# A serial tridiagonalization step with its scalars reordered and TensorE filler matmuls in its gaps

## The diff under test

From step 128 on TensorE multiplies a bfloat16 tile by itself into an unused PSUM bank at three places of each step; FILL gives the columns of the three pieces for each number of live chunks. In steps 130, 256 and 384 the third piece has 8192 columns. The results of these matmuls are not read. In the step itself the power is -1/2 instead of 1/2, and the scalars of the reflector come from another set of formulas; the vector v is formed on VectorE instead of GpSimd or ScalarE; with one live chunk two multiply and reduce pairs become single instructions; with two and one, the product y is formed before the root arrives and `zp` is formed on ScalarE from a GpSimd product. With three and four live chunks 6 or 8 of the matrix products are issued ahead of the matmul PS1. The pair w is formed behind the second half of the correlation. PSE and the turned vectors get other PSUM places.

```diff
+    FILL = {4: (0, 0, 0), 3: (1024, 1024, 768), 2: (1280, 1024, 640), 1: (1280, 768, 640)}
+    OPEN, OPENINGS = 8192, (130, 256, 384)
...
+        AHEAD = {4: 8, 3: 6, 2: 0, 1: 0}
...
+            def fill(columns):
+                for at in range(0, columns, N):
+                    w = min(N, columns - at)
+                    nc.tensor.matmul(vwp[:, 0:w], filler[:, 0:P], filler[:, 0:w], start=True, stop=True, skip_group_check=True)
...
+                ahead = AHEAD[C - c0]
+                if ahead:
+                    products_may_start()
+                    multiply(products[:ahead])
                 pe.wait_ge(parts_ready, k + 1)
                 nc.tensor.matmul(PS1[:, lo:hi], m.ones[:], parts[:, lo:hi], start=True, stop=True).then_inc(sums_ready, 1)
...
+                multiply(products[ahead:]).then_inc(ax_ready, 1)
...
+                fill(FILL[C - c0][0])
                 update(b, j, c0, 0)
                 pe.wait_ge(corner_ready, k + 1)
                 pe.wait_ge(dots_ready, k + 1)
                 nc.tensor.matmul(PS2[:, :, T1 * c0:], m.ones[:], P2[:, :, c0:, :].rearrange("p i c t -> p i (c t)"),
                                  start=True, stop=True).then_inc(pv_ready, 1)
+                fill(FILL[C - c0][1])
                 update(b, j, c0, 1)
...
                     nc.tensor.matmul(sides(PSE), m.ident[:, r:r + 1].broadcast_to([P, P]), sides(XV[:, cr, 0:2 * RIGHT]),
                                      start=True, stop=True).then_inc(rows_ready, 1)
+                fill(OPEN if k in OPENINGS else FILL[C - c0][2])
...
-                g.tensor_tensor(root[:], TT[:, k, 4:5], halves[:], ALU.pow).then_inc(root_done, 1)
+                g.tensor_tensor(root[:], TT[:, k, 7:8], minus_half[:], ALU.pow).then_inc(root_done, 1)
...
-                if C - c0 > 2:
-                    do.reach(es_done)
-                    g.tensor_tensor(XV[:, c0:, vslot(k)], XV[:, c0:, XS], es[:, c0:], ALU.add).then_inc(v_ready, 1)
...
+                if n == 1:
+                    v.tensor_tensor_reduce(tmpe[:, C - 1, lo:hi], WV[:, C - 1, lo:hi], PSE[:, lo:hi], 1.0, 0.0, ALU.mult,
+                                           ALU.add, CX[:, 0, C - 1:C]).then_inc(ce_ready, 1)
+                    return
...
+                lead_done = do.send(v.tensor_scalar(lead[:].bitcast(I32), lead_sum.bitcast(I32), 2 ** 31 - 1, None,
+                                                    ALU.bitwise_and))
...
+                den_done = do.send(v.scalar_tensor_tensor(den[:], size, root[:], lead[:], ALU.mult, ALU.add))
...
+                v.tensor_tensor(TT[:, k, 0:1], size, q, ALU.mult).then_inc(s_ready, 1)
...
+                inv_done = do.send(v.reciprocal(inv, den[:]))
+                dve.wait_ge(s_ready, k + 1)
+                v.scalar_tensor_tensor(XV[:, c0:C, vslot(k)], XV[:, c0:C, ES], TT[:, k, 0:1], XV[:, c0:C, XS], ALU.mult,
+                                       ALU.add).then_inc(v_ready, 1)
...
-                do.send(v.tensor_tensor(TT[:, k, 0:1], TT[:, k, 3:4], TT[:, k, 5:6], ALU.add))
-                t_done = do.send(v.scalar_tensor_tensor(TT[:, k, 1:3], TT[:, k, 3:4].broadcast_to([P, 2]), TT[:, k, 5:6],
-                                                        TT[:, k, 3:5], ALU.add, ALU.mult))
...
+                xt_done = do.send(v.scalar_tensor_tensor(xt[:, c0:C], xm[:, c0:C], inv, root[:].broadcast_to([P, n]),
+                                                         ALU.mult, ALU.mult))
+                v.scalar_tensor_tensor(minus_tau, root[:], -1.0, inv, ALU.mult, ALU.mult).then_inc(scalars_ready, 1)
```

More of the change, by code:

```diff
@@ L211, in tridiagonalize @@
         P2 = sb("P2", 3, C, T1)
-        scr = sb("scr", 2, 2, C * T1)
-        root, c2, p1, h, halves, ntau = (sb(n, 1) for n in ("root", "c2", "p1", "h", "halves", "ntau"))
-        xm, ax, y, zp, es, a, sa, gt = (sb(n, C) for n in "xm ax y zp es a sa gt".split())
+        scr = sb("scr", 2, 3, C * T1)
+        root, mv, hq, h, den, lead, minus_half = (sb(n, 1) for n in "root mv hq h den lead minus_half".split())
+        xm, xt, ax, y, ym, zp, a, sa, gt = (sb(n, C) for n in "xm xt ax y ym zp a sa gt".split())
         cols = sb("cols", 2, C, LAG)
-        EE = sb("EE", N, 4)
+        EE = sb("EE", N, 2)
+        filler = sb("filler", N, dt=BF)
         vwT = ctx.enter_context(nc.sbuf_tensor("h_vwT", [2 * LAG, 2, N], F32))
-        TT = m.urow[:].rearrange("p l n -> p (l n)")[:, 0:6 * N].rearrange("p (k t) -> p k t", t=6)
+        TT = m.urow[:].rearrange("p l n -> p (l n)").rearrange("p (k t) -> p k t", t=9)
         spare = m.x[:].rearrange("p b c f -> p (b c f)")
@@ L257, in region @@
             return (RIGHT, RIGHT + used) if blk % 2 else (ES - used, ES)
+        NARROW = N - 2 * P
+        narrow = lambda k: k - NARROW + 1
+        AHEAD = {4: 8, 3: 6, 2: 0, 1: 0}
         def col_of(k):
@@ L313, in _, with multiply, products_may_start @@
                 c0, (lo, hi) = first(k), span(k)
+                products = [(r, c, i) for r in range(c0, C) for c in range(c0, C) for i in range(3)]
+                def multiply(some):
+                    for r, c, i in some:
+                        t = nc.tensor.matmul(AX4[:, r, :], splits[version(k) % 2][i][:, c, r * P:(r + 1) * P],
+                                             XVb[:, c, 2 * XS + 1::68], start=(c == c0 and i == 0), stop=(c == C - 1 and i == 2))
+                    return t
+                def products_may_start():
+                    if j == switch(b):
+                        pe.wait_ge(split_done, C + OUTERS[b])
+                    pe.wait_ge(x_ready, k + 1)
+                    pe.wait_ge(e_ready, k + 1)
+                ahead = AHEAD[C - c0]
+                if ahead:
+                    products_may_start()
+                    multiply(products[:ahead])
                 pe.wait_ge(parts_ready, k + 1)
                 nc.tensor.matmul(PS1[:, lo:hi], m.ones[:], parts[:, lo:hi], start=True, stop=True).then_inc(sums_ready, 1)
[L316 to L325, removed]
+                if not ahead:
+                    products_may_start()
+                multiply(products[ahead:]).then_inc(ax_ready, 1)
                 if b and j == 1:
-                    pe.wait_ge(vT_taken, b)
-                    pe.wait_ge(wT_taken, b)
+                    pe.wait_ge(turned_taken, 2 * b)
                     if first(k - 2) < c0:
                         add(c0 - 1, b, (c0 - 1) * P, c0 * P)
+                fill(FILL[C - c0][0])
                 update(b, j, c0, 0)
@@ L371, in _ @@
                 pool.wait_ge(sums_copied, k + 1)
-                g.tensor_tensor(root[:], TT[:, k, 4:5], halves[:], ALU.pow).then_inc(root_done, 1)
+                g.tensor_tensor(root[:], TT[:, k, 7:8], minus_half[:], ALU.pow).then_inc(root_done, 1)
                 pool.wait_ge(ce_ready, k + 1)
-                a_done = do.send(g.tensor_tensor(a[:, c0:], CX[:, 0, c0:], col_of(k)[:, c0:], ALU.add))
+                do(g.tensor_tensor(a[:, c0:], CX[:, 0, c0:], col_of(k)[:, c0:], ALU.add))
                 wide = [P, C - c0]
+                if k >= NARROW:
+                    pool.wait_ge(y_ready, k + 2)
+                    g.tensor_tensor(ym[:, c0:], y[:, c0:], column(m.below, k + 1)[:, c0:], ALU.mult).then_inc(ym_ready, 1)
                 pool.wait_ge(s_ready, k + 1)
-                if C - c0 > 2:
[L378 to L381, removed]
-                    do.reach(es_done)
-                    g.tensor_tensor(XV[:, c0:, vslot(k)], XV[:, c0:, XS], es[:, c0:], ALU.add).then_inc(v_ready, 1)
-                do.reach(sa_done)
+                do(g.tensor_tensor(sa[:, c0:], a[:, c0:], TT[:, k, 0:1].broadcast_to(wide), ALU.mult))
                 pool.wait_ge(y_ready, k + 2)
@@ L407, in take_vw @@
                 K = 2 * min(LAG, STEPS - (blk - 1) * LAG)
[L408 to L411, removed]
+                act.wait_ge(turned_ready, 2 * blk - 1)
+                copy(vwT[0:K, 0, c0 * P:], turned(0, K)[:, c0 * P:]).then_inc(turned_taken, 1)
+                act.wait_ge(turned_ready, 2 * blk)
+                copy(vwT[0:K, 1, c0 * P:], turned(1, K)[:, c0 * P:]).then_inc(turned_taken, 1)
             for k in range(STEPS):
@@ L429, in _ @@
                         copy(cols[:, b % 2, c0:, 0:w], A[:, c0:, s0:s0 + w]).then_inc(cols_ready, 1)
[L430 to L435, removed]
+                act.wait_ge(q_ready, k + 1)
+                copy(TT[:, k, 5:6], TT[:, k, 3:4], scale=2.0)
+                nc.scalar.activation(TT[:, k, 6:7], TT[:, k, 3:4], ACT.Square).then_inc(weights_ready, 1)
+                if k >= NARROW:
+                    act.wait_ge(ym_ready, narrow(k))
+                    copy(zp[:, c0:], ym[:, c0:], scale=TT[:, k, 3:4]).then_inc(zp_ready, 1)
                 act.wait_ge(scalars_ready, k + 1)
-                copy(ntau[:], EE[:, k, 1:2], scale=-1.0).then_inc(ntau_ready, 1)
                 act.wait_ge(v_ready, k + 1)
@@ L448, in _ @@
                 copy(m.lap[:, c, c * P:(c + 1) * P], A[:, c, c * P:(c + 1) * P])
```

(54 more changed lines are left out.)

109 lines of the change are left out of this document (46 added, 63 removed).

## The program it belongs to

```python
d_inv_sqrt = jnp.where(deg > 0, jax.lax.rsqrt(deg), 0.0)
L = jnp.diag(deg) - A
L_norm = d_inv_sqrt[:, None] * L * d_inv_sqrt[None, :]
_, U = jnp.linalg.eigh(L_norm)
agg = jnp.einsum('mn,bnd->bmd', U.T, features)
h = jax.nn.relu(agg @ W1 + b1)
out = h @ W2 + b2
return jnp.einsum('nm,bmd->bnd', U, out)
```

## Baseline

| what | value |
|---|---|
| time, median of 3 runs (lowest to highest) | 3954.08 us (3952.24 to 3954.78) |
| span of the profiled execution | 3953.5 us |
| TensorE matmuls busy | 2806.0 us (71%), 20425 instructions |
| VectorE busy | 3100.6 us (78%), 18007 instructions |
| ScalarE busy | 893.8 us (23%), 3824 instructions |
| GpSimd busy | 1241.9 us (31%), 5223 instructions |
| matmul PS1 (line 315), 1020 instructions | 315.4 us, 399 ns each |
| matmul PSE (line 342), 1018 instructions | 337.5 us, 435 ns each |
| matmul PS2 (line 334), 1020 instructions | 315.3 us, 404 ns each |
| matrix products (line 323), 11514 instructions | 388.4 us, 169 ns each |
| GpSimd power (line 372), 510 instructions | 277.1 us, 543 ns each |

### Profiler output for the unedited kernel

The page is one execution under the profiler, slowest core; times in us unless marked ns, Lnnn a source line. Parts: engine busy times, 40 slices in busy tenths (PEclk is TensorE's granted clock), DMA queues, the critical chain, the costliest instruction groups (busy, mean ns, idle before and its releaser), DMA issues. The chain is left out here.

```text
span 3953.5 us, 75752 instructions
## 1 busy us (share of the span) xinstructions
PE 2806.0 (71%) x20425; PEld 2040.5 (52%) x20425; DVE 3100.6 (78%) x18007; ACT 893.8 (23%) x3824; POOL 1241.9 (31%) x5223
## 2 busy tenths in 40 slices
PE   5787787777776666665564658879799264669995
PEld 4666666666655545444444544545455143557533
DVE  7888888888888888888887888899899738973363
ACT  1222222222223333333331010111011002324303
POOL 3545555555555555555553111110000000001001
PEclk6555555555555555555555578989899677889967
DMA  1000000000000000000002000000000000000001
GB/s 63 2 2 2 2 2 2 2 2 2 2 2 2 1 1 2 1 1 1 1 1 91 1 1 1 1 1 1 0 1 1 0 0 0 0 0 1 1 0 43
DMA packets 23023, 23.89 MB, mean 6 GB/s; under 512 B 3024, under 2 KB 21328, under 8 KB 22096
## 3 DMA queue, kind: packets, MB, share of 16 engines
q1 hardware_dynamic: 22608, 19.17, 1.5%
HBM read 14.97 MB, written 4.19 MB: 5 GB/s over the span
## 5 line engine op out<-in xcount | busy, mean ns | idle before, releaser
L334 PE MATMUL h_sums<-h_P,ones 128*128 128x60 f32 (+3 forms) x1020 | 315.3, 404 | 244.8 <-DVE h_P L520 166.1
L342 PE MATMUL h_axp<-h_XV,ident 128*128 128x64 f32 x1018 | 337.5, 435 | 183.6 <-POOL h_XV L386 183.6
L804 PE MATMUL d_acc<-d_h,U 128*128 128x512 f32 x1024 | 464.2, 596 | 0.0
L315 PE MATMUL h_sums<-h_parts,ones 128*128 128x19 f32 (+2 forms) x1020 | 315.4, 399 | 189.0 <-DVE h_parts L473 167.4
L334 PEld LDWEIGHTS h_sums<-h_P,ones 128*128 128x128 f32 x1020 | 254.9, 310 | 305.4 <-issue 305.4
L323 PE MATMUL h_axp<-h_XV,x 128*128 128x4 bf16 x11514 | 388.4, 169 | 15.7 <-DVE h_CX L484 15.0
L315 PEld LDWEIGHTS h_sums<-h_parts,ones 128*128 128x128 f32 x1020 | 256.6, 312 | 274.8 <-DVE h_parts L473 234.9
L372 POOL TENSOR_TENSOR h_root<-urow,h_halves 128x1 f32<-128x1 f32 x510 | 277.1, 543 | 383.7 <-DVE urow L525 383.7
L342 PEld LDWEIGHTS h_axp<-h_XV,ident 128*128 128x128 f32 x1018 | 254.8, 311 | 266.4 <-DVE h_y L558 217.4
L323 PEld LDWEIGHTS h_axp<-h_XV,x 128*128 128x128 bf16 x11514 | 362.4, 105 | 32.7 <-DVE h_CX L484 23.7
L393 ACT ACTIVATE h_ntau<-h_EE 128x1 f32<-128x1 f32 x510 | 101.4, 199 | 846.1 <-DVE h_EE L556 838.2
(11 more groups left out here) (562 smaller groups left out, 6883.9 us busy)
## 6 DMA issues: line engine op xcount, KB each, us to landing
cut<-in_c_cut SPq DMA_DIRECT2D x1, 4608.0 KB, 14.3
x<-in_x SPq DMA_DIRECT2D x16, 256.0 KB, 4.5
out<-x SPq DMA_DIRECT2D x16, 256.0 KB, 2.2
adj<-in_adj SPq DMA_DIRECT2D x1, 1024.0 KB, 5.1
below<-in_c_below SPq DMA_DIRECT2D x1, 1024.0 KB, 7.4
neps<-in_c_neps SPq DMA_DIRECT2D x1, 1024.0 KB, 8.5
UT<-in_c_ramp SPq DMA_DIRECT2D x1, 1024.0 KB, 10.4
same<-in_c_same SPq DMA_DIRECT2D x1, 448.0 KB, 10.1
```

Of the source, the lines that this page charges most:

```text
L315: nc.tensor.matmul(PS1[:, lo:hi], m.ones[:], parts[:, lo:hi], start=True, stop=True).then_inc(sums_ready, 1)
L334: nc.tensor.matmul(PS2[:, :, T1 * c0:], m.ones[:], P2[:, :, c0:, :].rearrange("p i c t -> p i (c t)"), start=True, stop=True).then_inc(pv_ ...
L342: nc.tensor.matmul(sides(PSE), m.ident[:, r:r + 1].broadcast_to([P, P]), sides(XV[:, cr, 0:2 * RIGHT]), start=True, stop=True).then_inc(ro ...
L804: i = nc.tensor.matmul(acc, m.mixT[:, c, r * P:(r + 1) * P], src[:, :, c, :], start=False, stop=(c == C - 1), skip_group_check=True)
```

## Timing with the edit

Run time went down by 2.7%.

The changed kernel took 3847.85 us (median of 4 runs, 3840.77 to 3857.73); the kernel before took 3954.43 us beside it. The ratio is 0.9731, with a 95% interval of 0.9713 to 0.975: 106.6 us less. The profiled execution has a span of 3838.7 us, against 3953.5 us.

The account below looks back on a forecast made before the run. It took VectorE to nearly set the step, the rest being waits for small matmuls at half clock. From 3954 us it took 127 us (three, two, one chunks) and 6 us (four), added 9 us for openings: 3830 us, range 3720 to 3925.

Parts of the forecast that it names:

- The total: Whole kernel: 3830 us, range 3720 to 3925; chance of faster 0.88, same 0.03, slower 0.09.
- The cause given for the two- and one-chunk steps: Steps 256 to 509: full clock takes about 0.3 us off each of two chain matmuls; 0.4 us a step gained.
- the prediction's reason for a gain by reordering: One-chunk steps: reordering saves VectorE instructions (two reductions fused, zp moved away); with three and four chunks it adds some.
- Three live chunks: Steps 128 to 255: 128 steps gain 0.2 us each, less about 3 us for the opening of 8192 columns.
- a clock that falls to be raised again soon: Steps with fillers: at 1.2 GHz the fillers nearly fill TensorE, so a fallen clock soon rises again; no size given.
- Four live chunks: Steps 0 to 127: the first 128 steps gain about 0.05 us each, 6 us.
- The fillers at half clock: One-chunk step at 1.2 GHz: first filler piece, 1280 columns, takes 1.07 us and doesn't fit its 0.70 us gap.
- The bursts: Steps 130, 256 and 384: the three openings of 8192 columns cost about 3 us each beyond their gaps.

## Afterwards

### Why the prediction was right in sum, and which of its steps failed

The main cause of the gain is that with two and one live chunks the product y is formed while GpSimd computes the root, and its scaling is done off VectorE. With the fillers left out the reordered kernel took 3886.79 us against 3955.87 us, and its stages with two and one live chunks (steps 256 to 383 and 384 to 509) were 24.5 and 35.5 us shorter than before. With y put back behind the root and its scaling back on VectorE these 60 us were gone: the two stages stood 5 and 2.5 us above the kernel before, and the kernel took 3958.9 us. The scaling's place alone is worth 18 us of the kernel's time (3904.72 us). The second cause is TensorE's full clock in these same steps: fillers and bursts bring another 39 us, and the matmul between the column and the root (the sum over partitions) takes 0.41 us instead of 0.64. With four live chunks another 21.5 us come from the reordering, 15 us of them from eight matrix products issued ahead of that sum.

Against this stands a loss that the medians of the steps hide. Once in 16 steps the collected vectors are turned, and one of the two turns became a float32 matmul of twice the instructions, 1.49 us instead of 0.85 us with three live chunks, with the sum over partitions queued behind it. In these 31 steps the half from the column to the power is together 40 us longer in the reordered kernel than before (36 us without the products issued ahead). The traces of both kernels show it; no run put the transpose back by itself, so how much of the 40 us that would return is not known.

- **The total.** The prediction said 3830 us in a range of 3720 to 3925, and 3847.85 us was measured. It is close partly because errors cancel. In the profiled execution, and with 3 us for a burst counted into each of the last three stages, the four-chunk stage gained 17.5 us more than forecast, the two-chunk stage 6 us more and the one-chunk stage 13 us more, while the three-chunk stage came out 45 us on the other side.
- **The cause given for the two- and one-chunk steps was mis-sized.** It expected 0.4 us a step, from the full clock, with 0.3 us on each of two matmuls. The steps gained 54 and 60 us, 0.42 and 0.48 us each, so the sizes hold. But with the reordering alone, at half clock, they had already gained 24.5 and 35.5 us; the fillers added 29.5 and 24.5 us, about 0.2 us a step, what one matmul on the chain gives. Two matmuls were counted; the broadcast of the pair's row runs beside VectorE's work (in a one-chunk step of the changed kernel from 1902.23 to 1902.64, and VectorE came to its result at 1902.93). And the prediction's reason for a gain by reordering was the number of VectorE instructions, which it took to fall with one chunk. Counted over that stage they are 26 rows a step instead of 23 (a fused pair still shows as two rows), busy for 2.67 us instead of 2.87 us. With y and its scaling put back VectorE was busy for 2.73 us a step, still less than before, and the step was no shorter (3.51 us against 3.49 us): what counted was which instructions stand behind the root.
- **Three live chunks: the sign was wrong.** The prediction was 26 us less, 23 with the burst, and 22.5 us more was measured. Three things in it failed. It took a clock that falls to be raised again soon, and put no cost to it; the granted clock was 0.72 on average, and steps at half clock took 4.21 us in the median with TensorE filled to the end, against 3.64 us at full clock and 3.77 us before. Leaving filler and burst out of these steps gave back 10 us of the stage. It had nothing for the six matrix products now issued ahead of the sum over partitions: the sum queues behind them, and without them this stage was 9 us shorter. And it had nothing for the turned vectors: in the reordering alone, of the 12.5 us that this stage got longer, 11.8 us lie in the eight steps with a turn. Without the products ahead the other 120 steps are 6.8 us shorter than before, 0.06 us each, where the prediction had 0.2 us.
- **Four live chunks: 6 us forecast, 23.5 us measured.** There the products issued ahead are a gain: there are 48 of them, all behind the sum before, and late for the dot products; without the eight ahead the stage took 607 us instead of 592. The other 6.5 us have no run of their own; the kernel before also held these products until VectorE's correction was ready (TensorE idle for 0.34 us ahead of them at 453.38 us), and the change drops that wait. The prediction put 0.05 us a step to this stage and named no cause.
- **The fillers at half clock** were predicted right: a piece of 1024 columns takes 1.01 to 1.06 us, against 0.59 to 0.61 us at full clock, and leaves TensorE no gap. The fillers did raise the clock, and with no burst, but a clock that falls again and again is paid for each time. With the fillers in the old step, where the one-chunk stretch was granted 0.76, the kernel took 3960.41 us, no better than before.
- **The bursts** were put at 3 us each, 9 us in all, and that held: the three steps that have one took 2.9, 3.2 and 3.2 us less without it. Leaving them out gave 3837.03 us, some 11 us less than the change; they are needed for nothing here.

Not settled is why fillers of much the same size (2944, 2688 and 2816 columns a step) hold the clock at 0.95 to 1.00 with two and one live chunks and only at 0.72 with three. With one live chunk the same filler went with 0.97 in reordered steps of 376.5 / 126 = 3.0 us and with 0.76 in old ones of 436 / 126 = 3.5 us. But the length of the step isn't all of it: the old two-chunk steps with filler, 475.5 / 128 = 3.7 us long, were granted 0.90. No run changed the length of the step alone.

### What to carry to other kernels

In a chain across engines, find the instruction with the long fixed time that the busiest engine waits for (here a 543 ns power), and form everything that doesn't need its result while it runs; it is the work behind it that counts, not the count of instructions. Cut a loop at two such marks in the trace and compare both halves for each phase: that shows which part of a combined change acts where, and finds a phase that got slower inside a kernel that got faster. Compare sums as well as medians: a step that comes once in 16 and got 1.3 us longer shows in no median, and here such steps cost 40 us in a reordering that brought 69 us in all. Fillers for the clock pay only where the clock then stays up; at half clock each piece takes nearly twice its time and delays what follows, and issuing work ahead pays where that work is late (48 products a step), and costs where it isn't (27).

### What the runs showed of the hardware

- TensorE was busy for 60 to 80% of the time in the stretches read of the loop before (119.17 of 200 us with one chunk, 159.35 with four) and was granted 0.50 there; most of its matmuls were 4 to 64 columns wide. With 2688 to 2944 bfloat16 filler columns added to a step it was granted 0.70 to 1.00. The busy share of the profile alone doesn't tell which clock was granted: 159.35 of 200 us went with 0.50 before, and 162.32 of 200 us with 1.00 after.
- With one live chunk, multiply and reduce in one VectorE instruction shows as two rows (0.18 and 0.08 us, the second starting 0.11 us after the first), where the two single instructions before took from 1900.79 to 1901.20.
- Turning 32 float32 columns of a 128-row chunk shows as one TensorE instruction of 0.42 us as a transpose and as two of 0.42 us each as a matmul with the identity, both at half clock; three chunks took 0.85 and 1.49 us.
- Work put in a gap ahead of a late result is nearly free, and the same work behind it is not: y cost nothing seen while VectorE waited for the power, and 0.27 us a step behind it (1.64 to 1.91 us).
